# Quad loop of an S4-convolution and lookup-weight kernel: x and each Toeplitz half in one DMA transfer in place of four

**Profile.** The page is one execution under the profiler, slowest core; times in us unless marked ns, Lnnn a source line. Parts: engine busy times, 40 slices in busy tenths (PEclk is TensorE's granted clock), DMA queues, the critical chain, the costliest instruction groups (busy, mean ns, idle before and its releaser), DMA issues.

```text
span 1195.6 us, 22521 instructions
## 1 busy us (share of the span) xinstructions
PE 1044.4 (87%) x7798; PEld 738.6 (62%) x7798; DVE 550.0 (46%) x1274; ACT 245.3 (21%) x682; POOL 259.4 (22%) x248
## 2 busy tenths in 40 slices
PE   0137889898988988779999999999998889999998
PEld 0134656665665666534444555499998677777776
DVE  5985888888888888701002333422210112312111
ACT  3931222222222222200001111122112431001000
POOL 1043433344333344222332333310000000000000
PEclk9768999999999999979999999999999999999999
DMA  6226655556555565185443434173312530422321
GB/s 133 92 56 193 176 158 159 172 176 188 156 158 160 172 177 177 39 271 158 116 124 105 115 115 146 53 177 35 37 51 93 175 120 1 140 97 79 113 86 53
DMA packets 181191, 149.54 MB, mean 125 GB/s; under 512 B 117165, under 2 KB 145325, under 8 KB 181016
## 3 DMA queue, kind: packets, MB, share of 16 engines
q1 hardware_dynamic: 167816, 121.57, 36.5%
q0 software_dynamic: 7472, 26.88, 6.5%
q10 hardware_dynamic: 5856, 0.44, 0.3%
HBM read 117.27 MB, written 33.68 MB: 126 GB/s over the span
## 4 chain that ended last, share of the span: by engine, by line
PE 79%; DVE 10%; issue 5%; ACT 2%; DMA 2%; ACTq 1%; DVEq 0%; SPq 0%; POOL 0%; POOLq 0%
PE ps L987 26%; PE ps L968 20%; PE ps L859 13%; PE ps L875 10%; DVE ps L1276 2%; PE ps L1027 2%; PE ps L1083 2%; PE ps L941 1%; PE ps L1015 1%; PE ps L868 1%; DVE act L1292 1%; DVE w L1154 1%; ACT w L664 1%; DMA ruv<-k_pad 1%; PE ps L954 1%
## 5 line engine op out<-in xcount | busy, mean ns | idle before, releaser
L859 PE MATMUL ps<-ruv,act 128*128 128x136 bf16 x3072 | 215.3, 228 | 44.4 <-ACT w L664 43.4
L859 PEld LDWEIGHTS ps<-ruv,act 128*128 128x128 bf16 x3072 | 192.5, 101 | 93.6 <-ACT w L664 55.1
L968 PE MATMUL ps<-w,act 128*128 x544 | 240.7, 598 | 0.9 <-ACT act L728 0.8
L1276 DVE COPY_PREDICATED ps<-w,ps 128x384 f32<-128x384 uint8 (+7 forms) x768 | 210.0, 325 | 64.6 <-PE ps L859 56.4
L987 PE MATMUL ps<-mt,xs 128*128 128x512 f32 x768 | 184.4, 399 | 0.0
L968 PEld LDWEIGHTS ps<-w,act 128*128 128x128 f32 x544 | 102.5, 192 | 120.7 <-issue 120.7
L987 PEld LDWEIGHTS ps<-mt,xs 128*128 128x128 f32 x768 | 144.8, 189 | 36.5 <-issue 7.4
L534 POOL TENSOR_TENSOR ruv<-w,cst 128x408 bf16<-128x408 bf16 x128 | 118.1, 944 | 144.0 <-PE ps L859 93.4
L875 PE MATMUL ps<-ruv,w 128*32 128x512 f32 (+3 forms) x1536 | 142.7, 498 | 4.9 <-DMA ruv<-k_pad 4.9
L987 PE MATMUL ps<-w2t,xs 128*128 128x356 f32 (+1 forms) x864 | 140.6, 324 | 0.0
L987 PEld LDWEIGHTS ps<-w2t,xs 128*128 128x128 f32 x864 | 140.0, 188 | 0.5 <-issue 0.5
(11 more groups left out here) (201 smaller groups left out, 722.9 us busy)
## 6 DMA issues: line engine op xcount, KB each, us to landing
ruv<-k_pad SPq DMA_DIRECT2D x128, 256.0 KB, 3.8
act<-code_lo SPq DMA_DIRECT2D x128, 128.0 KB
act<-x_rows SPq DMA_DIRECT2D x32, 512.0 KB, 4.5
ruv<-sorted_rows SPq DMA_DIRECT2D x17, 520.0 KB, 3.5
w<-in_x SPq DMA_DIRECT2D x64, 128.0 KB, 4.3
out_rows<-act SPq DMA_DIRECT2D x16, 512.0 KB, 2.9
w<-in_L_ffn_W SPq DMA_DIRECT2D x8, 512.0 KB, 5.7
w<-in_L_cond_W SPq DMA_DIRECT2D x8, 512.0 KB, 7.1
```

The costliest lines, as they stand in the source:

```text
L859: mm = pe.matmul(ps[:, 2 + 2 * j + g, at:at + A17 * 8], oh[pr % 2][:, g, k * P:k * P + P], lb[pr % 2][:, g, part].rearrange("p o a -> p (o ...
L968: mm = pe.matmul(ps[:, bank, :], y_t[j % 2][:, k], w01[:, bass.ds(kind * (KC * L) + (L * k + TC * half), TC)], start=(k == 0), stop=(k == ...
L1276: ve.copy_predicated(rows[:, :, :, 0:w], m.unsqueeze(3).broadcast_to([P, 2, 8 * (end - first), w]), rows[:, :, :, w:2 * w]).then_inc(mux[s ...
```

**Timings so far.**

| what | before |
|---|---|
| time, median of 3 | 1199.18 us (1195.33 to 1200.19) |
| profiled execution: its time, its span | 1197.46 us, 1195.6 us |
| TensorE, VectorE busy | 1044.4 us (87%), 550.0 us (46%) |
| ScalarE, GpSimd busy | 245.3 us (21%), 259.4 us (22%) |
| mean granted TensorE clock | 0.957 of full speed |
| chain that ended last | TensorE 79%, VectorE 10%, issue 5%, DMA 2% |
| k_pad to `toe` | 128 transfers of 256 KB |

**Reference program.**

```python
def _L0_cond_ref(u, length, ...):          # u: x, 32 x 64 x 1024; length: 32 lengths
    mask = (arange(L) < length[:, None])
    u_m = u * mask[:, None, :]
    kernel = _get_kernel(log_dt, C, log_A_real, A_imag, L)      # 64 x 1024, one row per channel h
    y = irfft(rfft(u_m, n=2*L) * rfft(kernel, n=2*L))[..., :L]  # causal convolution along L
    y = y + u_m * D[:, None]
    return y * mask[:, None, :]

def _L0_ffn_ref(x, qweight, lut4, lut8, bias):
    high = norm(x, axis=-1) > 64.0
    # weights looked up from tables of 16 or 256 values per output row, by 4 or 8 bits of code
    return where(high[..., None], x @ w_h.T, x @ w_l.T) + bias

x = x + _L0_ffn_ref(_L0_cond_ref(x, ...), ...)
x = x + _L1_ffn_ref(_L1_cond_ref(x, ...), ...)   # W plus per-sample LoRA, then W plus gated low-rank part
```

**Modification.** In the quad loop the four transfers of 32 partitions that bring x become one of 128 partitions, and the four transfers of one channel that bring a half of the Toeplitz rows become one that covers the four channels. The bytes, their places and their order are the same, as are the waits ahead of each load. The counts on which the readers wait become 16 a quad in place of 64.

```diff
@@ quad_in (SyncE)
                 sp.wait_ge(xm_done, q + 1)
-                for hh in range(4):
-                    sp.dma_start(xq[32 * hh:32 * hh + 32], x_h[bass.ds(q * 4 + hh, 1)].rearrange("h b l -> (h b) l")
-                                 ).then_inc(xq_in, 16)
+                sp.dma_start(xq, x_h[bass.ds(q * 4, 4)]).then_inc(xq_in, 16)
...
                 def toeplitz_in(part, sem_in, used):
                     sp.wait_ge(used, q + 1)
-                    for hh in range(4):
-                        sp.dma_start(toe[:, hh, 512 * part:512 * part + 512],
-                                     toe_src[bass.ds(q, 1), :, hh, 512 * part:512 * part + 512]).then_inc(sem_in, 16)
+                    sp.dma_start(toe[:, :, 512 * part:512 * part + 512],
+                                 toe_src[bass.ds(q, 1), :, :, 512 * part:512 * part + 512]
+                                 .rearrange("q p h l -> (q p) h l")).then_inc(sem_in, 16)
@@ quad (GpSimd)
-                pl.wait_ge(xq_in, q * 64 + 64)
+                pl.wait_ge(xq_in, q * 16 + 16)
@@ quad (TensorE)
-                        pe.wait_ge(toe_hi_in, q * 64 + 64)
-                        pe.wait_ge(toe_lo_in, q * 64 + 64)
+                        pe.wait_ge(toe_hi_in, q * 16 + 16)
+                        pe.wait_ge(toe_lo_in, q * 16 + 16)
```

**Effect.** Change in run time: +0.24%.

The changed kernel takes 1202.12 us (median of 20 runs, 1197.97 to 1206.38) against 1199.61 us before: a ratio of 1.0024, 95% interval 1.0013 to 1.0035. It is slower by about 2.5 us, where 1 us faster was forecast. The profiled execution took 1202.05 us, its span is 1200.2 us.

A forecast was written before the change was run, and what follows sets the result against it. In the quad loop TensorE was taken as bound by its own products and the picking of weights. 1199.2 us less 1.0 us of issues in the first quad gave 1198 us, between 1191 and 1206 us.

The forecast's parts named there:

- the likeliest case: The whole kernel's time staying within 0.5% of the time before, given a chance of 0.79.
- the sum: The whole kernel: 1199.2 us before, less 1.0 us expected back in the first quad, gives 1198 us.
- In the later quads the change was put off the path: Later quads: lower-half transfers land at about 196.4 us, TensorE first reads at 200.17 us, a slack of about 3.8 us.
- Only the first quad's Toeplitz rows were put on the path: First quad: TensorE idles 4.9 us for the last landing at 101.49 us; at most those 4.9 us, 0.4%, can be had.
- an x that is issued 3 us earlier: Quad loop: issuing x 3 us earlier frees nothing that anyone waits for.
- About 1 us was expected back from the Toeplitz rows: First quad: of 3.25 us of issues about 1 us comes back, as the same 2 MB still have to come.
- One transfer of 1 MB, landing later than four: Later quads: landing at about 205 us, 4.7 us after TensorE wants it, 15 quads make about 1270 us; slower: chance 0.14.

**Why the prediction was wrong.**

The main cause: the single transfer of x runs on 4 DMA engines in place of 16, because its source has the four channels as its slowest dimension, and the codes of the lookup weights, which SyncE issues behind it and VectorE turns into its one-hot products, queue on those engines. With x from 128 rows that lie one behind the other, still one transfer of 512 KB, and everything else as changed, x landed 3.4 us after its issue and not 10.1 us, VectorE's wait of 5.3 us was gone and the kernel took 1196.65 us, 0.9972 of the time before (0.9952 to 0.9991), where the changed kernel takes 1.0024 of it (1.0013 to 1.0035).

The measured time, 2.5 us above that before where 1 us less was forecast, lies inside the stated 1191 to 1206 us and within 0.5%, the likeliest case. That is luck: no term of the sum holds what made it slower.

The completions of the codes show the queue itself. The first half of the codes comes in four transfers of eight completions each. In the changed kernel 16 of these 32 came from 62.8 to 65.6 us and the other 16 from 67.5 to 70.5 us, around and behind the four of x (67.0 to 68.1 us). With x in two transfers of two channels 24 had come by 67.5 us and the last 8 came from 71.7 to 74.6 us, around and behind the last two of x (71.2 and 72.4 us). Half of the completions were late in the one, a quarter in the other, as they are when four or two of the eight engines of the codes are those of x.

The dose and the wait go together in the profiled executions (engines: completions a transfer; wait: VectorE for the codes ahead of its first one-hot products; start: first issue of Toeplitz rows; the times are medians, beside which the kernel before took 1199.07 to 1199.61 us; that of the column quarters is not clear of no change):

```
x of a quad in                                Toeplitz   engines  x landed after  wait    start     time
one transfer, 128 rows in a row               merged     16       3.4 us          0       91.1 us   1196.65 us
four transfers of one channel                 merged     16       4.6 us          0       91.9 us   1197.16 us
four transfers of one channel (before)        four       16       4.4 us          0       91.2 us   1199.61 us
four transfers of a column quarter            four       4        8.9 us          4.4 us  94.5 us   1201.05 us
one transfer (the change)                     merged     4        10.1 us         5.3 us  95.0 us   1202.12 us
one transfer                                  four       4        10.8 us         5.8 us  94.8 us   1202.73 us
two transfers of two channels                 four       2        14.9 us         9.9 us  98.5 us   1209.61 us
```

Point by point:

- **In the later quads the change was put off the path: right.** The middle quads of the changed kernel are as long as before, 25.6 us. The slack was smaller than the 3.8 us of the prediction, which put the median landing of one transfer behind the last of four issues: before, the last of the four landed at 197.55 us, 2.6 us ahead of TensorE's use at 200.17 us.
- **Only the first quad's Toeplitz rows were put on the path: the step that failed.** The sum took only waits that the trace before shows, and asked of the other loads only when they are issued. It took an x that is issued 3 us earlier for something that frees nothing and costs nothing, and never asked how long the new transfer takes, nor who stands behind it. The first x is loaded at 58 us, ahead of the quad loop that the prediction looked at. Behind it come the codes, then VectorE's one-hot products, the SSM kernel, its store and the Toeplitz rows. On this chain the codes had 1.6 us to spare (landed at 65.0 us, first used at 66.65 us). The new transfer of x landed 10.1 us after its issue in place of 4.4 us, the codes came 5.5 us later, and the Toeplitz rows started 3.8 us later: that is what the sum lacked.
- **About 1 us was expected back from the Toeplitz rows: right in kind.** With them alone merged, those of the first quad landed 9.1 us after their first issue in place of 10.3 us. The kernel took 1197.16 us, 0.9976 of the time before (0.9958 to 0.9993): between 0.8 and 5.0 us faster, so 1 us is not ruled out. TensorE's wait for them fell from 4.9 us to 4.3 us in all (3.6 us in the first quad, 0.7 us in the second). Part of the rest may be the clock of TensorE: in the profiled executions it was granted at 1.2 GHz for 6.8 us at the first convolution before, where TensorE had idled 4.9 us, and for 3.4 us with the Toeplitz rows merged, where it had idled 3.6 us; one execution each doesn't settle that.
- **The two parts may not add up to the whole.** With x alone in one transfer the kernel took 0.27% longer, with the Toeplitz rows alone merged 0.24% less, with both 0.24% longer. The gap of 0.21% between the sum and the whole is not clear of the intervals. If there is one, the traces offer a reason: with both, the second quad's x and codes are issued right behind the merged Toeplitz rows, and VectorE waits for codes once more in the first quad, 2.5 us, which neither part alone shows. That this took back what the merged Toeplitz rows gave is not shown.
- **One transfer of 1 MB, landing later than four, was named as the way to slower: the wrong transfer.** The merged Toeplitz halves count 16 completions as before; at one quad boundary the lower half landed 5.5 us after its issue (194.12 to 199.7 us), ahead of TensorE's use at 201.98 us, and after the first quad TensorE waited for none in the changed kernel. With the Toeplitz rows alone merged it waited once, 0.7 us, for one that landed 8.6 us after its issue. Their slowest dimension is the 128 partitions. The way to a slower kernel lay in the transfer that the prediction waved through.

The Trainium skill has the rule that would have shown it: the page "DMA: Bandwidth & Descriptors", section "Why a DMA increments its semaphore by 16 and not by 1", says that a transfer issued from SyncE uses the largest number of engines, up to 16, that divides the slowest dimension of both its sides, and the lowest-numbered ones. This case's traces agree: 4 completions for four channels, 2 for two, 8 for the codes (whose source has 8 as its slowest dimension), 16 for 128 rows; that the lowest-numbered engines are taken fits with the codes, of whose completions half came late behind x on four engines and a quarter behind x on two, but no row here names an engine.

What the order of issue can mend was tried too: with the codes issued ahead of x in every quad the first wait went and the Toeplitz rows started at 90.97 us, but x then moved some 10 us later in each quad, VectorE waited 5.0 us in ten quads for the scatter of the sorted rows, and the kernel took 1205.48 us, 1.0056 of the time before (1.0035 to 1.0077). In both orders that were tried the slow load of x came with a new wait.

**What to carry to other kernels.**

Before merging transfers, read off the slowest dimension of both sides of the merged one: four loads of [32, n] that each spread over 16 engines can become one of [4, 32, n] that spreads over 4, as here, though the destination still has 128 partitions. Then ask who is issued behind it on the same queue, and what the first reader of that has for slack, in the prologue as well as in the steady loop. A transfer whose landing time vanishes from the page, or a queue that loses more small packets than the merge accounts for, was the sign here that fewer engines carry it.

**What the runs showed of the hardware.**

- A transfer on few DMA engines delays not only its own reader: the eight issues of codes behind it took 8.69 us of SyncE in place of 5.36 us, and 12.37 us behind x on two engines. Single issues took up to 1.98 us behind x on four engines, at most 0.78 us before: SyncE's issues are held back as well as the bytes.
- The first 512 KB of x landed 3.4 us after the issue on 16 engines, 10.1 us on four and 14.9 us on two (there in two transfers): 128 KB an engine in 10.1 us, 256 KB an engine in 14.9 us. Over the 16 quads the medians are 7.3, 11.2 and 15.0 us. Halving the engines did not double the time; whether the load on four was itself mixed with the codes, or holds a cost that doesn't grow with the bytes, the runs don't tell.
- Four transfers of 1 MB in all, issued one after another, and one transfer of 1 MB differ by 1 us or so in the time from the first issue to the last byte: the 2 MB of the first quad took 10.3 us in eight transfers and 9.0 us in two (95.0 to 104.0 us in the changed kernel), and the lower half of a quad took 6.9 us in the median in four transfers, 6.4 us in one, and 7.8 us in one with x's four transfers issued behind it.
